# Cross-attention and mixture-of-experts kernel: the k parts are repeated when stored instead of when loaded, and the order of steps is another

## What was changed

dram_k has six rows of parts instead of three. The store writes parts 0 to 2, then 0 to 1, then 0, for each of the two batches: six transfers instead of two. The load takes all 96 rows of kstack in one transfer instead of three. The semaphore counts follow. All the tables of phases and lags have other numbers; shown are PERIOD, OWN and a few lines of them.

```diff
-    dram_k = nc.dram_tensor("dram_k", [2, 3, DH, UT], bf16).ap()
+    dram_k = nc.dram_tensor("dram_k", [2, REP, DH, UT], bf16).ap()
-    PERIOD = 32.13
-    OWN = [0.0, 16.57, 46.73, 78.74]
+    PERIOD = 32.1
+    OWN = [0.0, 16.2, 46.34, 78.48]
...
     AT0 = {
...
-        "A": [-18.6, -18.55, -15.27, -13.57, -11.15, -6.41, -5.08, -2.51], "M": [-7.41, 0.3],
+        "A": [-20.0, -19.8, -18.74, -10.47, -8.07, -6.57, -4.56, -1.68], "M": [-9.5, 1.18],
...
-        "down": [3.37, 4.4, 6.45, 15.99, 16.52, 21.61, 24.39, 37.13], "kspill": [-39.03],
-        "qspill": [-57.57, -49.47, -39.44], "gather": [-42.43, -38.25],
+        "down": [5.57, 6.83, 7.61, 17.53, 17.6, 19.65, 19.66, 34.36], "kspill": [-27.7],
+        "qspill": [-56.12, -40.88, -33.81], "gather": [-40.6, -33.42],
...
     LAG_SP = {
-        "load": [-0.73], "kspill": [-11.58], "qspill": [6.2], "gather": [14.47], "M": [-0.74], "wload": [6.87],
+        "load": [-1.46], "kspill": [-10.03], "qspill": [7.17], "gather": [15.57], "M": [0.0], "wload": [0.05],
...
             def k_spill(u):
...
-                    sp.wait_ge(sem(f"stack_in{r}"), 3 * 16 * (u // 2))
-                for t in range(T):
-                    sp.dma_start(dram_k[r, :, :, t * P:(t + 1) * P].rearrange("a d x -> d a x"),
-                                 kpart[64 * t:64 * t + DH, r, :, :]).then_inc(sem(f"k_spill{r}"), 16)
+                    sp.wait_ge(sem(f"stack_in{r}"), 16 * (u // 2))
+                row = 0
+                for parts in (3, 2, 1):
+                    for t in range(T):
+                        sp.dma_start(dram_k[r, row:row + parts, :, t * P:(t + 1) * P].rearrange("a d x -> d a x"),
+                                     kpart[64 * t:64 * t + DH, r, 0:parts, :]).then_inc(sem(f"k_spill{r}"), 16)
+                    row += parts
...
             def gather(u, i):
...
-                    sp.wait_ge(sem(f"k_spill{r}"), T * 16 * (u // 2 + 1))
-                    row = 0
-                    for parts in (3, 2, 1):
-                        sp.dma_start(kstack[row:row + parts * DH, r, :], dram_k[r, 0:parts].rearrange("a d t -> (a d) t"))\
-                          .then_inc(sem(f"stack_in{r}"), 16)
-                        row += parts * DH
+                    sp.wait_ge(sem(f"k_spill{r}"), 3 * T * 16 * (u // 2 + 1))
+                    sp.dma_start(kstack[0:KS, r, :], dram_k[r].rearrange("a d t -> (a d) t")).then_inc(sem(f"stack_in{r}"), 16)
                     sp.wait_ge(sem(f"q_spill{r}"), 3 * 16 * (u // 2 + 1))
```

More of the change, by code:

```diff
@@ L63, in xattn_moe_ffn_kernel @@
     AT0 = {
-        "load": [-121.96], "ln1": [-167.92], "xn": [-79.89], "ctxT": [-113.86], "xT": [-88.38], "kv": [-60.34],
-        "q": [-61.9], "qrest": [-47.85], "qmid": [-54.64], "qlast": [-41.3], "vt": [-40.9],
[3 rows of a table removed]
-        "gate": [44.42], "loc": [51.66], "gw": [-53.98], "bias": [-164.11], "up": [19.76, 21.13, 22.81, 25.08],
-        "down": [3.37, 4.4, 6.45, 15.99, 16.52, 21.61, 24.39, 37.13], "kspill": [-39.03],
-        "qspill": [-57.57, -49.47, -39.44], "gather": [-42.43, -38.25],
+        "load": [-85.34], "ln1": [-149.33], "xn": [-104.39], "ctxT": [-100.1], "xT": [-82.87], "kv": [-67.23],
@@ L72, in xattn_moe_ffn_kernel @@
+        "q": [-64.97], "qrest": [-48.83], "qmid": [-60.21], "qlast": [-46.52], "vt": [-52.18],
[3 rows of a table added]
+        "gate": [42.63], "loc": [47.65], "gw": [-47.56], "bias": [-183.32], "up": [19.56, 21.5, 23.13, 24.78],
+        "down": [5.57, 6.83, 7.61, 17.53, 17.6, 19.65, 19.66, 34.36], "kspill": [-27.7],
+        "qspill": [-56.12, -40.88, -33.81], "gather": [-40.6, -33.42],
     }
     AT1 = {
-        "load": [-99.27], "ln1": [-83.69], "xn": [-73.9], "ctxT": [-49.2], "xT": [-40.26], "kv": [-44.35],
-        "q": [-39.92], "qrest": [-33.06], "qmid": [-32.6], "qlast": [-35.98], "vt": [-31.6],
[3 rows of a table removed]
@@ L79, in xattn_moe_ffn_kernel @@
-        "gate": [36.06], "loc": [47.18], "gw": [-115.98], "bias": [-41.61], "up": [20.79, 24.07, 26.35, 26.65],
-        "down": [-1.91, 3.38, 6.38, 6.73, 7.62, 8.74, 9.22, 11.36], "kspill": [-22.94],
-        "qspill": [-39.52, -33.36, -32.0], "gather": [-35.8, -31.6],
+        "load": [-98.66], "ln1": [-94.96], "xn": [-68.04], "ctxT": [-46.31], "xT": [-37.5], "kv": [-44.49],
+        "q": [-39.39], "qrest": [-34.12], "qmid": [-32.1], "qlast": [-41.45], "vt": [-43.31],
[3 rows of a table added]
+        "gate": [35.6], "loc": [47.4], "gw": [-95.41], "bias": [-26.08], "up": [20.81, 23.61, 26.44, 26.83],
@@ L82, in xattn_moe_ffn_kernel @@
+        "down": [-1.72, 1.05, 1.35, 2.24, 5.09, 7.21, 7.97, 11.97], "kspill": [-23.35],
+        "qspill": [-36.12, -35.6, -33.2], "gather": [-36.64, -34.73],
     }
     AT = {
-        "load": [-99.27], "ln1": [-65.07], "xn": [-74.12], "ctxT": [-49.51], "xT": [-40.83], "kv": [-44.33],
-        "q": [-39.84], "qrest": [-32.21], "qmid": [-33.8], "qlast": [-41.05], "vt": [-31.71],
[3 rows of a table removed]
-        "gate": [36.47], "loc": [40.7], "gw": [-115.52], "bias": [-41.61], "up": [19.53, 23.07, 25.22, 26.03],
-        "down": [-4.47, -3.16, -2.55, -2.21, 3.41, 7.49, 7.6, 8.21], "kspill": [-23.71],
@@ L91, in xattn_moe_ffn_kernel @@
-        "qspill": [-39.0, -34.14, -32.2], "gather": [-39.04, -28.23],
+        "load": [-98.66], "ln1": [-64.48], "xn": [-70.49], "ctxT": [-49.69], "xT": [-40.12], "kv": [-44.38],
+        "q": [-39.89], "qrest": [-31.13], "qmid": [-32.44], "qlast": [-41.04], "vt": [-32.47],
[3 rows of a table added]
+        "gate": [35.26], "loc": [40.0], "gw": [-97.05], "bias": [-26.53], "up": [20.7, 23.66, 24.52, 26.24],
+        "down": [-4.89, -4.47, -4.4, -1.18, 2.84, 5.41, 6.43, 9.71], "kspill": [-24.39],
+        "qspill": [-37.01, -29.07, -28.72], "gather": [-32.54, -30.28],
@@ L94, in xattn_moe_ffn_kernel @@
     LAG_PE = {
-        "core": [0.18], "gate": [-0.58], "loc": [0.39], "A": [-0.29], "B": [1.48], "PV": [0.14], "part": [-3.02],
-        "up": [-0.14], "down": [1.3], "oT": [1.96], "proj": [2.76], "M": [0.0], "q": [2.88], "kv": [1.23],
-        "vt": [3.03], "xT": [0.07], "ctxT": [-3.22], "ein": [-2.2], "vec": [-0.38],
+        "core": [-1.39], "gate": [0.0], "loc": [1.29], "A": [-0.29], "B": [1.61], "PV": [1.13], "part": [-2.69],
+        "up": [-0.17], "down": [0.8], "oT": [2.13], "proj": [1.8], "M": [-0.86], "q": [2.69], "kv": [1.3],
@@ L98, in xattn_moe_ffn_kernel @@
+        "vt": [1.37], "xT": [-0.48], "ctxT": [-0.24], "ein": [-3.06], "vec": [-0.08],
     }
     LAG_ACT = {
-        "core": [0.27], "gw": [-1.96], "B": [1.32], "PV": [0.0], "up": [0.12], "oT": [0.0], "M": [-1.65],
-        "q": [3.26], "kv": [0.46], "xT": [0.08], "ctxT": [0.5], "qmid": [-1.97], "ein": [0.0], "ws1": [-8.8],
-        "small": [-0.3], "ws2": [-9.45],
+        "core": [-0.24], "gw": [-0.19], "B": [1.32], "PV": [0.62], "up": [-0.4], "oT": [0.3], "M": [-2.09],
+        "q": [2.13], "kv": [0.27], "xT": [-0.36], "ctxT": [-1.01], "qmid": [-2.18], "ein": [-0.05], "ws1": [-7.74],
@@ L103, in xattn_moe_ffn_kernel @@
+        "small": [1.14], "ws2": [-8.34],
     }
     LAG_DVE = {
[L105 to L108, removed]
+        "core": [-4.24], "gate": [0.02], "loc": [0.04], "A": [-1.52], "gw": [0.39], "o": [-5.41], "proj": [1.58],
@@ L109, in xattn_moe_ffn_kernel @@
+        "M": [-1.33], "vt": [-0.02], "ln1": [-4.38], "ln2": [-4.75], "down": [-0.14], "ein": [-0.6],
+        "qrest": [-5.48], "small": [4.74], "vec": [-1.53], "up": [1.58], "ws2": [-4.89], "xn": [0.23],
+        "qlast": [7.16], "ws1": [-5.42], "low": [0.83],
     }
     LAG_POOL = {
-        "core": [-1.09], "gw": [-5.91], "kv": [1.04], "ln1": [-7.2], "ln2": [-13.94], "xn": [17.39],
-        "bias": [-5.95], "down": [-1.09], "qlast": [2.39], "end": [-1.71], "small": [1.65], "ws1": [1.57],
+        "core": [-0.49], "gw": [-5.0], "kv": [-0.99], "ln1": [-8.08], "ln2": [-8.49], "xn": [10.46],
@@ L113, in xattn_moe_ffn_kernel @@
+        "bias": [-4.82], "down": [-0.97], "qlast": [1.59], "end": [-2.53], "small": [-0.04], "ws1": [1.57],
     }
     LAG_SP = {
-        "load": [-0.73], "kspill": [-11.58], "qspill": [6.2], "gather": [14.47], "M": [-0.74], "wload": [6.87],
-        "ein": [-0.33], "down": [22.49], "zero": [6.44], "late": [-0.08], "w1load": [0.0], "end": [-0.11],
-        "small": [-4.1], "w2load": [-0.31],
+        "load": [-1.46], "kspill": [-10.03], "qspill": [7.17], "gather": [15.57], "M": [0.0], "wload": [0.05],
@@ L118, in xattn_moe_ffn_kernel @@
+        "ein": [-15.14], "down": [23.82], "zero": [0.37], "late": [0.38], "w1load": [0.0], "end": [4.67],
+        "small": [0.0], "w2load": [0.07],
     }
     LOADS = {
-        "late": [-144.38], "vec": [-54.54], "zero": [-35.35, -3.3, 28.51, 32.36], "weights": [-4.1, 22.87, 37.29],
-        "ws1": [16.66, 22.27], "ws2": [29.23, 41.24],
+        "late": [-100.81], "vec": [-49.09], "zero": [-26.79, -0.4, 34.75, 39.02], "weights": [6.45, 35.25, 39.1],
+        "ws1": [15.31, 24.77], "ws2": [28.48, 39.89],
```

(12 more changed lines are left out.)

## The computation

```python
x = x + xattn(layernorm(x), ctx, ctx, w_q, w_kv, w_concat)
#   c = concat([mem, kv]); qh = q @ w_q; k, v = split(c @ w_kv)
#   out = softmax(einsum('bhid,bjd->bhij', qh, k) / sqrt(16)) @ v;  out @ w_concat
x = x + ffn(layernorm(x), ...)
#   attn_out = layer_norm(x, nw, nb); combine, dispatch = top1_gate(attn_out, wg, capacity=256)
#   h = gelu(dispatched @ inter_w[e] + inter_b[e]); expert_out = h @ output_w[e] + output_b[e]
#   out = res_mlp(attn_out) * coef[0] + moe_out * coef[1] + residual
```

## Baseline

| | |
|---|---|
| median of 3 runs | 363.18 us (360.46 to 363.59) |
| profiled execution | 363.18 us, span 361.5 us |
| TensorE matmul busy | 322.6 us (89%), 2514 instructions |
| VectorE / ScalarE / GpSimd busy | 228.9 / 243.1 / 160.4 us |
| granted TensorE clock, mean | 0.982 |
| chain that ended last | PE 73%, DVE 7%, DMA 5%, POOL 5% |
| dram_k<-kpart | 16 issues of 12 KB, 2.3 us to landing |
| kstack<-dram_k | 24 issues, 8 each of 24, 16 and 8 KB, 1.8, 1.7 and 1.6 us to landing |

### One profiled run, no edit

One profiled execution on the slowest core, in us unless ns is written; L12 is line 12 of the kernel. 1 busy time (PEld: TensorE's weight loads), 2 busy tenths in 40 slices (PEclk: granted clock), 3 DMA queues, 4 the chain that ended last, 5 costly groups with the idle time before them and its releaser, 6 DMA issues.

```text
span 361.5 us, 7011 instructions
## 1 busy us (share of the span) xinstructions
PE 322.6 (89%) x2514; PEld 279.6 (77%) x2514; DVE 228.9 (63%) x577; ACT 243.1 (67%) x439; POOL 160.4 (44%) x219
## 2 busy tenths in 40 slices
PE   3775967989999999999999989999899999999990
PEld 2543534868798788798788776898899999999990
DVE  4333556895676676686675665466667887788640
ACT  3223277793289379488587586688699999999740
POOL 4140123455876575664754652538112323231322
PEclk9999999996999999999999999999999999999996
DMA  6694768136005505505306206451598788773212
GB/s 187 196 249 102 246 196 232 44 98 174 6 30 173 145 1 171 132 4 154 89 6 183 58 17 216 148 176 47 150 290 282 213 248 257 205 235 61 26 20 29
DMA packets 51466, 49.67 MB, mean 137 GB/s; under 512 B 5660, under 2 KB 48616, under 8 KB 51432
## 3 DMA queue, kind: packets, MB, share of 16 engines
q1 hardware_dynamic: 48360, 45.02, 41.6%
q0 software_dynamic: 3072, 4.21, 6.0%
HBM read 33.65 MB, written 15.43 MB: 136 GB/s over the span
## 4 chain that ended last, share of the span: by engine, by line
PE 73%; DVE 7%; DMA 5%; POOL 5%; ACT 4%; issue 3%; SPq 2%; POOLq 0%; DVEq 0%
PE ubank L679 22%; PE mbank L679 10%; PE mbank L849 8%; PE mbank L850 8%; PE mbank L851 8%; PE mbank L674 5%; PE sbank L734 3%; PE pbank L766 3%; PE sbank L756 3%; DVE smax L1074 2%; PE pbank L775 1%; PE mbank L708 1%; DMA qstack<-dram_q 1%; DMA qstack<-nmax 1%; DVE qres L1051 1%
## 5 line engine op out<-in xcount | busy, mean ns | idle before, releaser
L984 ACT ACTIVATE h<-ubank,vecT 128x256 f32<-128x256 f32 x128 | 53.3, 467 | 12.9 <-PE ubank L679 12.8
L849 PE MATMUL mbank<-w2rh,hh 128*128 128x256 f32 x192 | 60.2, 314 | 0.9 <-DVE qres L1051 0.5
L647 POOL DMA_INDIRECT out_rows<-yrow,rowid x16 | 28.4, 1773 | 73.1 <-DVE yrow L1219 73.1
L1074 DVE TENSOR_REDUCE smax<-sbank 128x4 f32<-128x512 f32 x64 | 42.3, 684 | 22.7 <-PE sbank L734 22.4
L851 PE MATMUL mbank<-w2rh,hl 128*128 128x256 f32 x192 | 54.8, 286 | 0.0
L1197 DVE TENSOR_TENSOR hl<-h,hh 128x512 fp32r<-128x512 f32 x64 | 43.7, 696 | 14.0 <-ACT hh L865 13.9
L921 ACT ACTIVATE p<-sbank 128x512 f32<-128x512 f32 x64 | 36.1, 592 | 24.4 <-PE sbank L756 24.1
L850 PE MATMUL mbank<-w2rl,hh 128*128 128x256 f32 x160 | 46.1, 288 | 0.0
L865 ACT ACTIVATE hh<-h 128x512 fp32r<-128x512 f32 x64 | 40.4, 632 | 2.0
L679 PE MATMUL ubank<-aoh,w1rh 128*128 128x256 f32 x192 | 40.9, 294 | 0.1
L849 PEld LDWEIGHTS mbank<-w2rh,hh 128*128 128x128 f32 x192 | 37.5, 195 | 2.0 <-DVE qres L1051 0.8
(11 more groups left out here) (159 smaller groups left out, 767.0 us busy)
## 6 DMA issues: line engine op xcount, KB each, us to landing
qstack<-dram_q SPq DMA_DIRECT2D x16, 384.0 KB, 4.8
w1e<-in_L_ffn_inter_w SPq DMA_DIRECT2D x6, 1024.0 KB, 9.5
w2e<-in_L_ffn_output_w SPq DMA_DIRECT2D x6, 1024.0 KB, 5.9
dram_q<-qpart SPq DMA_DIRECT2D x8, 384.0 KB, 3.1
dispatched<-zrow SPq DMA_DIRECT2D x4, 516.0 KB, 7.4
drow<-dispatched SPq DMA_DIRECT2D x8, 258.0 KB, 5.2
xs<-in_x SPq DMA_DIRECT2D x8, 256.0 KB, 2.9
ctxs<-in_ctx SPq DMA_DIRECT2D x8, 256.0 KB, 3.4
```

Of the source, the lines that this page charges most:

```text
L647: pool.indirect_dma_start(out=out[:, :], in_=yrow[:, e % 2, t, :], in_offset=None, compute_op=ALU.add, out_offset=bass.IndirectOffsetOnAxi ...
L849: nc.tensor.matmul(b[:, 0:D], hi, wh, start=(f == 0), stop=False)
L984: nc.scalar.activation(h[:, n % 2, f, :], place["up", n, c][:, j, :], ACT.Gelu_apprx_tanh, bias=vecT[:, col:col + 1]).then_inc(sem("gelu_d ...
L1074: V.reduce_max(smax[:, g // HG, hs:hs + 4], place["A", u, g][:, :].rearrange("p (h t) -> p h t", h=4), AX)\
```

## Forecast, written ahead of the run

The prediction took TensorE as the limit in the middle and experts, with most to gain or lose in the first 60 us. Transfers at about +0.5 us and the new order at -1.5 us led to 362.2 us, range 357.5 to 367 us.

## On the chip

Run time went up by 0.79%.

The kernel after takes 365.81 us (364.55 to 366.99, 10 runs) against 362.77 us before (360.46 to 365.25, 10 runs): ratio 1.0079, 95% interval 1.0054 to 1.0103. It is slower by 3.0 us. Single runs of either kernel spread over 2.4 to 4.8 us, so a difference of two traces is read as an accounting and the medians as the result.

The account below looks back on a forecast made before the run.

Parts of the forecast that it names:

- within 1% the likeliest: Whole kernel: chance 0.47 of a time within 1%, against 0.28 faster and 0.25 slower by over 1%.
- That TensorE bounds the middle and the experts: Middle and experts: TensorE is busy 150.95 of 158 us and 105.38 of 116 us, so only the order of work shifts.
- The start's sum: Unit 0, SyncE's queue: 2.0 us more for stores, 1.3 us less for loads, perhaps 0.5 us waiting; all transfers about +0.5 us.
- the saved loads give about 1 us back in unit 1: Unit 1: the saved kstack loads stand behind the maxima and return about 1 us of the delay.
- From unit 2 on the spill and the gather have tens of microseconds of room: Units from 2 on: the transfers have ample slack, so their change was counted as nothing.
- The -1.5 us for the new order: All steps reordered: a gain of 1.5 us, with wide error, touching the waits on maxima (4.8 us in all) and the start.
- The strongest way to the other side: Slower case: six stores in units 0 and 1 delay q stores in full, new order opens middle waits; 368 us.

## Review

### Why it became slower, and where the prediction was right or wrong

The prediction said 362.2 us, within 1% the likeliest; measured are 365.81 us against 362.77 us before, ratio 1.0079 (1.0054 to 1.0103), a slowdown inside 1% and inside the range of 357.5 to 367 us, but to the other side of the 0.6 us gain it forecast.

**Main cause.** The change lengthens the chain that feeds the first scores of each unit (q parts stored to DRAM, landed, gathered back), and TensorE waits at its end. With the new transfers and the old order of steps the kernel took 366.1 us against 362.5 us (ratio 1.0089, 1.0056 to 1.0122): the transfers are enough for the whole loss. The traces show it act in two ways.

- In unit 0 the six k stores take 2.97 us of SyncE's serial queue instead of 1.09 us, on the chain of waits of the kernel after. The q gather goes out 0.93 us later after the first q store (6.07 against 5.14 us), and the first scores start 11.4 to 11.9 us after that store in the four traces that have six k stores there ahead of the last q stores, 9.6 to 9.9 us in the six that have two.
- From unit 2 on the six k stores hold back the first q stores, so that the three q stores mostly go out back to back. With the old order and the new transfers from unit 2 on, the last of them took 2.7 to 4.2 us to land in all six units; before, 1.7 to 1.8 us in five and 3.2 us in one. SyncE, with one kstack load to issue instead of three, then stood waiting for this landing for 10.8 us in all, where it was 0.7 us before, and issued the q gather when it came. In the kernel after it was 9.8 us. TensorE's waits ahead of the first scores of units 2 to 7 sum to 1.3 to 2.7 us in the five traces with the six k stores ahead of the q stores, and to 0 to 0.6 us in four with the old transfers.

**The new order does not help, it costs by itself.** With the old transfers and the new order the kernel took 365.5 us against 362.5 us (ratio 1.0069, 1.0040 to 1.0098). In the start VectorE takes 1.2 us of statistics of a later unit ahead of the first maxima while the scores lie ready. In the trace of that kernel 1.5 us of 3.0 us are lost by unit 7, and 1.5 us at the hand-over to the experts, at the lower clock. The halves do not add, 3.6 and 3.0 us apart and 3.0 us together, and the start shows one reason. Where the scores come 1.8 us later anyway, those statistics fit in the gap: the first negated maxima come 14.8 us after the first q store before, 16.0 us with the new order alone, 15.8 us with the new transfers alone, and 16.5 us with both, not 17.0.

**Step by step.**

- That TensorE bounds the middle and the experts, and that no matmul changes, held: 151.31 us busy in 60 to 218 us against 150.95 us, and equal counts.
- The start's sum, four more stores against two fewer loads, first scores of unit 0 some 1 us later and +0.5 us in the end, was right about the issues and too small in all. The q gather went out 0.93 us later. The first scores came 1.6 to 2.0 us later, because the gather also took longer to land: 5.2 to 5.7 us in four traces with six k stores in unit 0, 4.3 to 4.7 us in the six with two. The sum had no term for that. A 516 KB store of zeros, also pushed back by the six stores, is in flight longer beside the gather; that it is the reason is not shown. x1 of unit 0, its tokens after attention, was 1.4 us late in the profiled pair, part of which is execution to execution.
- That the saved loads give about 1 us back in unit 1 held: from the first kstack load to the q gather it is 0.62 us instead of 1.55 us, and the scores of unit 1 start 0.95 us later than before, where those of unit 0 start 2.64 us later.
- "From unit 2 on the spill and the gather have tens of microseconds of room", counted as nothing, is the step that failed. No row stood behind it. In the kernel before, the q gather lands only 0.6 us ahead of the first scores in unit 5, and 1.1 to 3.4 us in units 2 to 4, 6 and 7. With the new transfers only from unit 2 on the kernel still took 365.3 us against 362.1 us (ratio 1.0065, 1.0033 to 1.0097), with a wait of 1.34 us at unit 5. In the kernel after it is 1.22 us.
- The -1.5 us for the new order had the wrong sign: +3.0 us alone. In the kernel after TensorE's waits on the maxima fell from 4.8 to 2.8 us, as hoped, and more was lost elsewhere. Only those waits stood behind this term.
- The strongest way to the other side, at 368 us, named the q stores delayed in full and new waits in the middle from the new order. The last q store of unit 0 was delayed by 1.8 us, and the waits came, at 365.8 us; but they come with the old order too, so the transfers make them.

**The clock at the hand-over was not in the sum.** In the kernel after TensorE fell to its lower clock, granted 0.57, after 2.40 us of idle time ahead of the first expert, and some 12 matmuls at 0.21 instead of 0.12 us each cost 1.1 us. The same happened with the new order alone (0.68), the new transfers alone (0.82) and the new transfers from unit 2 on (0.63), after waits of 2.25, 2.51 and 2.27 us, and not in the kernel before, idle for 2.19 us. The Trainium skill, in "TensorE: Matmul & The Clock Gate", section "What's actually happening", says that the same kernel shows different numbers of slow matmuls from run to run; no run here shows it for one kernel, as each has one trace. From kernel to kernel the q projection of unit 2 took 1.89, 2.48, 3.29 or 3.51 us, by when the clock came back. With 14 dummy transposes in that wait the clock stayed up and the kernel after took 364.5 instead of 365.8 us; the kernel before gained nothing (362.6 us), which leaves 1.9 us between them. But with further dummy work in the start they were 3.1 us apart again (362.7 and 365.9 us). So the clock costs about 1 us in one pair and nothing in the other; it does not make the loss by itself.

**What stays open.** The difference of the profiled pair, 2.8 us, closes to 0.1 us: 1.4 us at x1 of unit 7, 0.2 us for the rows of expert 0 to land, 1.1 us of clock; how much of each is in the medians is not settled, as one kernel's executions spread over as much as the effect. What of the new order costs time beyond VectorE's start and the hand-over is open: the one hybrid of old and new tables took 388.3 us because its halves did not fit. That SyncE's issue time is the binding part is shown in unit 0's chain of waits alone. That the q stores land late because they go out back to back is argued from the traces: with the old transfers and the new order, the one later unit whose q stores went out 0.5 us apart also had the last one land in 2.8 us, and the others mostly 1.7 us. No run spaced the q stores out. Landings above 3.2 us need something more, as they also occur with the old transfers (3.6 us in unit 5 of the kernel before with dummy work at the hand-over). In eight of the nine landings above 3.3 us a 16 KB packet of the instruction queue, about 1 us long, was in flight, but so it was in unit 5 of the kernel before, whose landing took 1.7 us; what it does is not shown. A rival that no run separates is the 1,024 additional DMA packets. With the stores moved behind the q stores, and the kstack load behind the first q gather, the kernel took 368.4 us against 363.0 us, so moving them did not help.

### What to carry to other kernels

The issues of one queue are serial work like an engine's: 0.42 to 0.56 us each in unit 0 here. Saving two loads for four more stores is a loss if the stores stand on a chain and the loads only fill a wait that stays. A burst of issues costs even where it is hidden: the transfers behind it go out together, and the last lands later. Before granting a step "room", take each repetition in the trace and compare the landing of its last transfer with the start of its consumer; in this kernel, whose TensorE is busy for 95% of the middle, the smallest room was 0.6 us. Two changes that each delay the same consumer overlap, so their costs have to be measured together and apart.

### What the runs showed of the hardware

- The issue of a small store on SyncE takes 0.42 us at the median of the kernel after, whatever its size, 4 to 12 KB, but single ones take up to 1.59 us. In unit 0 the six took 2.97 us, longer than one of them takes to land (1.9 to 2.4 us at the median in 100 to 160 us). The Trainium skill, in "DMA: Bandwidth & Descriptors", section "Issuing engines are not separate DMA queues", calls the time to initiate a DMA usually small relative to the DMA itself; for one store the trace agrees roughly, for six in a row it differs.
- The last q store, 128 KB, mostly takes 1.7 to 1.8 us to land when it goes out 1.2 us or more behind the one before it, and 2.7 to 3.0 us when all three go out 0.5 to 0.7 us apart, in units 2 to 7; some take up to 4.2 us.
- The record of the granted clock and the matmuls' own times can disagree. Before, the record shows 1.00 in 16 to 44 us while a q projection took 3.75 us there and 1.89 us at 46 us; after, the same projection took 3.75 us with 0.50 on record. The Trainium skill, in "TensorE: Matmul & The Clock Gate", section "Seeing it yourself", warns that these events were unreliable on trn2; the trace agrees. The mean clocks of 0.982 and 0.936 of the two profiles therefore say little.
- Dummy transposes of the identity held the full clock over the hand-over in all four kernels that had them, but did not raise it in the start, where 0.50 stayed on record in 32 to 40 us.
